# Five engines' work lists reordered, and the small PSUM banks dealt out again, in an attention-and-experts kernel

### What is the reference?

```python
bias = einsum('bijd,dh->bhij', y, Wb)                 # y = layernorm(x)
q, k, v = y @ Wq, y @ Wk, y @ Wv                      # 160 rows, 4 heads x 32
sim  = einsum('brihe,brjhe->brhij', q, k) * scale + bias[:, None]
attn = softmax(where(mask, sim, -1e9))
o    = einsum('brhij,brjhe->brihe', attn, v)
x    = x + (o * sigmoid(y @ Wg)) @ Wo
t    = layernorm(x)
probs = softmax(t @ router_w + router_b); top_p, top_i = top_k(probs, 2)
out  = x + sum_k top_p/sum(top_p) * (t @ expert_w + expert_b)[top_i]
```

### What was edited?

Each engine keeps the same operations, but their order in a step differs on GpSimd, ScalarE, VectorE and TensorE, some move to the neighbouring step (`exponent` and `keep_m` of ScalarE, `rest_max`, `sumsq2` and `share(5)` of VectorE, `og_low(0)`, `mix_rest(2)` and `mix_halves(3)` of GpSimd), and most users of the small banks sit in another bank. The bound N_CONST of a wait for constants in the first phase goes from 22 to 23.

```diff
@@ -196,7 +196,7 @@
                 body(i * 2 + first, first % 2)
                 body(i * 2 + (first + 1), 1 - first % 2)
 
-        N_MEMSET, N_CONST = 18, 22
+        N_MEMSET, N_CONST = 18, 23
         TAIL = 4
 
         def run_phase1(eng, step):
@@ -443,24 +443,24 @@
 
             def step(n, a):
                 b = 1 - a
+                if on(n - 4): mix_halves(n - 4, 3)
+                if on(n - 4): mix_rest(n - 4, 2)
                 if on(n - 4): mix_rest(n - 4, 3)
-                if on(n - 2): og_low(n - 2, 0)
                 if on(n - 4): mix_halves(n - 4, 4)
                 if on(n - 4): mix_rest(n - 4, 4)
                 if on(n - 4): residual(n - 4, a)
                 if on(n - 2): center(n - 2, a)
                 if on(n - 1): rinv_low(n - 1)
-                if on(n - 3): weigh_kept(n - 3, 2)
                 if on(n - 2): norm2(n - 2, a)
                 if on(n - 3): mix_halves(n - 3, 0)
+                if on(n - 3): weigh_kept(n - 3, 2)
                 if on(n - 2): low2(n - 2, a)
-                if on(n - 3): mix_halves(n - 3, 1)
                 if on(n - 3): mix_rest(n - 3, 0)
                 if on(n - 1): og_low(n - 1, 1)
+                if on(n - 3): mix_halves(n - 3, 1)
+                if on(n - 1): og_low(n - 1, 0)
+                if on(n - 3): mix_halves(n - 3, 2)
                 if on(n - 3): mix_rest(n - 3, 1)
-                if on(n - 3): mix_halves(n - 3, 2)
-                if on(n - 3): mix_halves(n - 3, 3)
-                if on(n - 3): mix_rest(n - 3, 2)
 
             run_steps(pool, step)
 
@@ -629,27 +629,27 @@
 
             def step(n, a):
                 b = 1 - a
-                if on(n): exponent(n, a, 0)
-                if later(n + 1): qk_high(n + 1, b, 0, 0, ps_m)
-                if on(n + 1): tanh_gate(n + 1, b, 1, ps_r)
-                if on(n - 4): keep_coef(n - 4, banks16[1])
-                if on(n): keep_v_rest(n, a, ps_o)
-                if on(n): keep_m(n, a, 1, ps_x)
-                if on(n + 1): tanh_gate(n + 1, b, 0, ps_o)
+                if on(n): keep_v_rest(n, a, ps_r)
+                if on(n + 1): tanh_gate(n + 1, b, 1, ps_x)
+                if on(n - 3): router_exp(n - 3)
                 if on(n - 1): rinv_high(n - 1)
-                if on(n - 3): router_exp(n - 3)
+                if on(n - 3): keep_expert(n - 3, 2, ps_x)
                 if on(n - 2): square2(n - 2, a)
-                if on(n - 3): keep_expert(n - 3, 2, ps_x)
+                if on(n + 1): tanh_gate(n + 1, b, 0, ps_r)
                 if on(n): exponent(n, a, 1)
-                if on(n): keep_v(n, a, ps_x)
+                if on(n): keep_v(n, a, ps_m)
+                if on(n - 2): high2(n - 2, a)
+                if later(n + 2): qk_high(n + 2, a, 1, 0, ps_m)
+                if on(n - 1): og_high(n - 1, 1)
+                if on(n + 1): keep_m(n + 1, b, 0, ps_r)
+                if on(n - 2): keep_xs2(n - 2, a, banks16[0])
+                if later(n + 2): qk_high(n + 2, a, 0, 1, ps_m)
                 if on(n - 1): og_high(n - 1, 0)
-                if on(n - 2): high2(n - 2, a)
-                if later(n + 2): qk_high(n + 2, a, 1, 0, ps_x)
-                if on(n + 1): keep_m(n + 1, b, 0, ps_m)
-                if on(n - 2): keep_xs2(n - 2, a, banks16[0])
-                if on(n - 1): og_high(n - 1, 1)
-                if later(n + 2): qk_high(n + 2, a, 0, 1, ps_x)
-                if later(n + 2): qk_high(n + 2, a, 1, 1, ps_r)
+                if later(n + 2): qk_high(n + 2, a, 1, 1, ps_x)
+                if on(n + 1): exponent(n + 1, b, 0)
+                if later(n + 2): qk_high(n + 2, a, 0, 0, ps_m)
+                if on(n - 3): keep_coef(n - 3, banks16[0])
+                if on(n + 1): keep_m(n + 1, b, 1, ps_r)
 
             run_steps(act, step)
 
@@ -954,47 +954,47 @@
 
             def step(n, a):
                 b = 1 - a
-                if on(n - 4): share(n - 4, 5)
-                if on(n - 3): sumsq2(n - 3, b)
-                if on(n - 2): normed(n - 2, 0, ps_x)
                 if on(n - 2): normed(n - 2, 1, ps_r)
+                if on(n - 4): weigh(n - 4, 0, ps_x)
                 if on(n - 4): weigh(n - 4, 1, ps_o)
-                if on(n - 4): weigh(n - 4, 0, ps_m)
+                if on(n - 2): normed(n - 2, 0, ps_r)
+                if on(n): row_max(n, 1)
+                if later(n + 1): qk_low(n + 1, b, 1, 0, ps_m)
+                if on(n - 1): invert(n - 1, ps_x)
                 if on(n - 4): share(n - 4, 6)
-                if on(n): rest_max(n)
+                if on(n - 4): weigh(n - 4, 3, ps_r)
                 if on(n - 4): share(n - 4, 7)
-                if on(n - 1): invert(n - 1, ps_r)
-                if later(n + 1): qk_low(n + 1, b, 1, 0, ps_x)
-                if on(n): row_max(n, 1)
-                if on(n - 4): weigh(n - 4, 3, ps_m)
                 if on(n - 3): logits(n - 3, ps_o)
-                if later(n + 1): qk_low(n + 1, b, 1, 1, ps_r)
                 if on(n - 3): route(n - 3, 1)
                 if on(n - 3): route(n - 3, 2)
-                if later(n + 1): qk_low(n + 1, b, 0, 1, ps_x)
+                if later(n + 1): qk_low(n + 1, b, 0, 1, ps_m)
                 if on(n - 3): route(n - 3, 3)
+                if later(n + 1): qk_low(n + 1, b, 1, 1, ps_x)
                 if on(n - 3): route(n - 3, 4)
                 if on(n - 3): route(n - 3, 5)
-                if on(n - 4): weigh(n - 4, 4, ps_r)
+                if on(n - 4): weigh(n - 4, 4, ps_o)
                 if on(n - 3): route(n - 3, 6)
                 if on(n - 3): route(n - 3, 7)
+                if on(n - 3): route(n - 3, 8)
+                if on(n - 1): gated(n - 1, b, 1, ps_x)
                 if later(n + 1): qk_low(n + 1, b, 0, 0, ps_m)
-                if on(n - 3): route(n - 3, 8)
-                if on(n - 1): gated(n - 1, b, 1, ps_o)
                 if on(n - 3): route(n - 3, 9)
                 if on(n - 3): route(n - 3, 10)
                 if on(n + 1): row_max(n + 1, 0)
+                if on(n - 3): route(n - 3, 11)
+                if on(n - 3): route(n - 3, 12)
+                if on(n - 2): attention_out(n - 2, a, ps_o)
+                if on(n - 3): share(n - 3, 1)
+                if on(n - 2): total2(n - 2, a)
+                if on(n - 3): share(n - 3, 2)
+                if on(n - 2): mean2(n - 2, a)
+                if on(n - 3): share(n - 3, 3)
+                if on(n + 1): rest_max(n + 1)
                 if on(n - 1): gated(n - 1, b, 0, ps_m)
-                if on(n - 2): attention_out(n - 2, a, ps_r)
-                if on(n - 3): route(n - 3, 11)
-                if on(n - 2): total2(n - 2, a)
-                if on(n - 3): route(n - 3, 12)
-                if on(n - 2): mean2(n - 2, a)
+                if on(n - 3): share(n - 3, 4)
+                if on(n - 2): sumsq2(n - 2, a)
+                if on(n - 3): share(n - 3, 5)
                 if on(n - 4): finish(n - 4, a, ps_m)
-                if on(n - 3): share(n - 3, 1)
-                if on(n - 3): share(n - 3, 2)
-                if on(n - 3): share(n - 3, 3)
-                if on(n - 3): share(n - 3, 4)
 
             run_steps(dve, step)
 
@@ -1268,38 +1268,38 @@
                 if not isinstance(n, int) or n == LOOP_END:
 
                     last[id(psS)] = max_done[1], n + 1
-                    last[id(ps_r)] = qkl_done[1][1], n + 2
-                    last[id(ps_m)] = prod_done[3], n - 3
                     last[id(ps_o)] = lg_done, n - 2
-                    last[id(ps_x)] = qkl_done[0][1], n + 2
+                    last[id(ps_r)] = prod_done[3], n - 3
+                    last[id(ps_m)] = qkl_done[0][1], n + 2
+                    last[id(ps_x)] = qkl_done[1][1], n + 2
                 if on(n): scores(n, a, 0)
-                if on(n - 4): experts(n - 4, a, 4, ps_r)
+                if on(n - 4): experts(n - 4, a, 4, ps_o)
+                if on(n): turn_max(n, 1, ps_r)
                 if later(n + 1): project_qk(n + 1, b, 0, 0, ps_m)
-                if on(n - 1): attend(n - 1, b, 1, ps_o)
-                if on(n + 1): project_gate(n + 1, b, 1, ps_r)
-                if on(n - 4): turn_coef(n - 4, ps_x, banks16[1])
+                if on(n - 1): attend(n - 1, b, 1, ps_x)
+                if on(n - 4): turn_coef(n - 4, ps_o, banks16[0])
                 if on(n + 1): max_scores(n + 1, b, 0)
-                if on(n): project_v_rest(n, a, ps_o)
+                if on(n): project_v_rest(n, a, ps_r)
                 if on(n - 1): attend(n - 1, b, 0, ps_m)
-                if on(n): turn_max(n, 1, ps_x)
-                if on(n - 2): project_out(n - 2, ps_r)
-                if on(n + 1): project_gate(n + 1, b, 0, ps_o)
+                if on(n + 1): project_gate(n + 1, b, 1, ps_x)
+                if on(n - 2): project_out(n - 2, ps_o)
+                if on(n + 1): project_gate(n + 1, b, 0, ps_r)
                 if on(n - 3): experts(n - 3, b, 2, ps_x)
+                if on(n): scores(n, a, 1)
```

(19 more changed lines are left out.)

### What does the profiler show before the change?

One profiled execution on the slowest core, in us unless ns is written; L12 is line 12 of the kernel. 1 busy time (PEld: TensorE's weight loads), 2 busy tenths in 40 slices (PEclk: granted clock), 3 DMA queues, 4 the chain that ended last, 5 costly groups with the idle time before them and its releaser, 6 DMA issues.

```text
span 899.2 us, 40916 instructions
## 1 busy us (share of the span) xinstructions
PE 818.6 (91%) x15532; PEld 543.4 (60%) x15532; DVE 778.2 (87%) x1818; ACT 501.9 (56%) x1049; POOL 645.3 (72%) x1029
## 2 busy tenths in 40 slices
PE   1999688999999999999999999999999999999643
PEld 1898346666666666666666666666666666666411
DVE  8998445999999999999999999999999999998754
ACT  3886345655655565565655556555565555665310
POOL 6994002587878778787778777777787877888776
PEclk9999999999999999999999999999999999999855
DMA  4563000011111001010010101100010100100000
GB/s 123 193 199 132 30 17 32 25 40 33 47 39 36 29 29 51 29 36 29 29 51 29 36 29 40 41 33 33 29 47 33 36 29 29 51 24 18 24 7 16
DMA packets 32461, 40.82 MB, mean 45 GB/s; under 512 B 6288, under 2 KB 27280, under 8 KB 32400
## 3 DMA queue, kind: packets, MB, share of 16 engines
q1 hardware_dynamic: 31920, 39.95, 13.6%
q10 hardware_dynamic: 480, 0.02, 0.0%
HBM read 13.74 MB, written 6.55 MB: 23 GB/s over the span
## 4 chain that ended last, share of the span: by engine, by line
PE 71%; POOL 10%; DVE 9%; issue 8%; ACT 1%; DVEq 0%; DMA 0%; POOLq 0%; ACTq 0%
PE psS L1117 12%; PE psS L1092 7%; PE psS L1124 5%; PE ps_r L1148 3%; POOL ln_s L375 3%; PE ps_o L1174 3%; PE ps_m L1174 2%; PE psS L1136 2%; PE ps_o L1177 2%; PE ps_m L1177 2%; PE psS L1097 2%; POOL xn L378 2%; PE ps_o L1008 2%; DVE prod L943 2%; POOL add L428 1%
## 5 line engine op out<-in xcount | busy, mean ns | idle before, releaser
L825 DVE TENSOR_REDUCE negm<-psS 128x12 f16<-128x1920 f32 x80 | 145.3, 1816 | 19.5 <-PE psS L1102 17.7
L428 POOL TENSOR_TENSOR add<-prod 128x256 f32<-128x256 f32 x160 | 116.1, 726 | 1.0 <-DVE prod L943 0.9
L433 POOL TENSOR_TENSOR add<-add 128x128 f32<-128x128 f32 x200 | 91.2, 456 | 5.0 <-issue 0.2
L375 POOL TENSOR_TENSOR ln_s<-ln_s,half 128x5 f32<-128x5 f32 (+1 forms) x60 | 86.2, 1437 | 8.0 <-DVE ln_s L737 7.3
L545 ACT ACTIVATE pt_a<-psS 128x1280 f32<-128x1280 f32 x40 | 49.5, 1238 | 71.1 <-PE psS L1126 71.1
L416 POOL TENSOR_TENSOR og_lo<-og,og_hi 128x320 f16<-128x320 f32 x80 | 63.3, 793 | 32.5 <-ACT og_hi L582 32.5
L394 POOL TENSOR_TENSOR xc<-x,ln_s 128x320 f32<-128x320 f32 x40 | 28.9, 722 | 79.0 <-DVE ln_s L874 79.0
L545 ACT ACTIVATE pt_b<-psS 128x1920 f32<-128x1920 f32 x40 | 70.8, 1771 | 17.0 <-PE psS L1136 16.9
L1117 PE MATMUL psS<-bt_hi,ident 128*128 128x320 f16 (+1 forms) x320 | 67.8, 334 | 8.7 <-issue 5.5
L435 POOL TENSOR_TENSOR ymix<-add 128x64 f32<-128x64 f32 x200 | 64.3, 321 | 15.7
L1092 PE MATMUL psS<-bm,ident 128*128 128x480 f16 (+1 forms) x320 | 68.4, 337 | 1.2 <-ACT pt_a L545 1.1
(11 more groups left out here) (287 smaller groups left out, 2950.4 us busy)
## 6 DMA issues: line engine op xcount, KB each, us to landing
xin<-in_x SPq DMA_DIRECT2D x20, 320.0 KB, 2.9
xs_all<-xs_pair SPq DMA_DIRECT2D x20, 320.0 KB, 2.5
xs_q<-xs_all SPq DMA_DIRECT2D x40, 160.0 KB, 2.1
xs_v<-xs_all SPq DMA_DIRECT2D x40, 160.0 KB, 2.1
xin<-in_x SPq DMA_DIRECT2D x40, 160.0 KB, 2.2
out<-res SPq DMA_DIRECT2D x40, 160.0 KB, 1.8
w_raw<-in_expert_w SPq DMA_DIRECT2D x2, 128.0 KB
eb_raw<-in_expert_b SPq DMA_DIRECT2D x15, 2.0 KB
```

Of the source, the lines that this page charges most:

```text
L375: pool.tensor_tensor(ln_s[a][:, 3, 0:w], ln_s[a][:, 2, 0:w], half[:, 0:w], ALU.pow).then_inc(own, 1)
L428: pool.tensor_tensor(add1[t % 2][:], prod_of(t)[:, 0:4, :], prod_of(t)[:, 4:8, :], ALU.add).then_inc(mix_step[t], 1)
L433: pool.tensor_tensor(add2[t % 2][:], add1[t % 2][:, 0:2, :], add1[t % 2][:, 2:4, :], ALU.add).then_inc(mix_step[t], 1)
L825: dve.tensor_reduce(negm[c][:, :, 0:slots], psS[:, :, 0:slots * N].rearrange("i h (s j) -> i h s j", s=slots), AX.X, ALU.max, negate=True) ...
```

### How fast was the old version?

| what | value |
|---|---|
| time, median of 3 runs | 902.15 us (900.57 to 903.08) |
| the profiled execution: its time, and its span | 900.99 us, 899.2 us |
| TensorE busy, share of the span | 818.6 us, 91% |
| VectorE busy | 778.2 us, 87% |
| GpSimd busy | 645.3 us, 72% |
| ScalarE busy | 501.9 us, 56% |
| chain that ended last: TensorE, GpSimd, VectorE, issue | 71%, 10%, 9%, 8% |
| VectorE from 400 to 500 us | 93.46 us busy |
| one `weigh` (VectorE, 128 x 512 from PSUM) | 685 ns |
| the `row_max` of three slots and of two | 2.16 us and 1.47 us |
| one `finish` (VectorE, into the result) | 0.49 us |

### What happened to the run time?

The kernel now needs 2.5% less time.

The kernel after took 878.81 us (median of 4 runs, 878.26 to 879.29), and the one before 901.50 us in the runs beside it and earlier: a ratio of 0.9748 with a 95% interval of 0.9736 to 0.9760. That is 22.7 us faster, three times the forecast 7 us and outside the forecast range of 882 to 908 us.

What follows compares the result with a forecast made beforehand. TensorE was taken to bound the main phase, so only idle time could go: 0.78 us a trip over 15 trips, 11.7 us, of which about 60%, 7 us, was counted, giving 895 us, range 882 to 908 us.

Steps and rivals of the forecast that it cites:

- waits at the loop's edge: TensorE's idle time once per two-step loop trip, between one step's second scores pass and the next's first: 0.78 us.
- The step that failed: Main phase: TensorE bounds it, busy 98.04 of 100 us; the change takes no work away, so only idle time can go.
- 60% of 0.78 us: Share of each trip's idle time expected to go, since VectorE keeps the loop's edge and normed feeds spread_inverse at once: 7 us.
- the wait for am: TensorE's turn_max waits for rest_max's result, about 0.25 us; rest_max a step earlier makes it ready long before.
- row_max would have 2 us more: row_sums now lies between max_scores and the next scores, giving VectorE's row_max (1.47 us) some 2 us more.
- The way to slower: Banks chain TensorE to late VectorE work: 0.4 us in some 38 steps adds 15 us, about 910 us; slower, chance 0.27.
- three new waits for late VectorE work: On TensorE: project_v waits for finish, turn_coef for weigh(4) (0.69 us long), a projection for invert; 0.4 us a step if they stop it.

### Why was the prediction wrong?

The forecast was 895 us: faster by 7 us, from waits at the loop's edge. The kernel took 878.8 us, 22.7 us faster. The direction was right and the size was not: waiting that the profile books as busy time, on VectorE and on TensorE, went too.

**The main cause.** In the kernel before, a step was a ring through two engines. TensorE ran from `scores` to spread_inverse, VectorE from its first `normed` to the last result that TensorE needs, and TensorE then started the next `scores`. The change took rest_max and two small operations on coefficients, share(6) and share(7), out of VectorE's part, and that part went from 6.07 to 5.21 us in a step without the loop's edge, waits for TensorE included. Most of the time of the three had been waiting for GpSimd: rest_max has 16 elements a partition and took 0.74 us, and it ended 29 to 33 ns after an operation of GpSimd in 22 cases of 22; where the change puts it, it takes 0.18 us. The cast of share(6) took 0.47 us in that step and ended 54 to 57 ns after one; in one run, where it began as GpSimd's operation was ending, it took 0.14. Moving rest_max, share(5) and share(7), on VectorE only, made the old kernel 9.7 us faster (891.62 against 901.30 us), the largest part that a single edit reproduced.

**The second cause**, worth about as much by the traces, is where TensorE's waits stand. Each `scores` and `max_scores` begins with two or three wait instructions about 0.11 us apart, which cost time even when they are met, unless long matmuls ahead of them hide it. While VectorE held the step this counted for little: seven such waits fewer made the old kernel 3.8 us faster, and the step without the loop's edge no shorter. In the kernel after TensorE's own list holds the step without the loop's edge: VectorE's invert waits for row_sums there, and starts 67 or 68 ns after its modelled end in 11 cases of 11. In this kernel six met waits put behind five matmuls of 64 columns cost 7.4 us (886.20 against 878.81); behind four matmuls of 512 columns they cost nothing (878.87). From `scores` to the end of row_sums TensorE takes 15.99 us in the kernel after. It took 16.29 us for the same operations in the old kernel with VectorE's three moves, max_scores ahead of row_sums and row_max ahead of invert, whose step without the edge was 18.11 us; this 0.30 us is what lies between 18.11 and 17.81. At expert_bias alone it is 0.33 us before against 0.15 after.

**The step that failed** was the first: TensorE is busy 98.04 of 100 us, "so only idle time can go", and the idle time recurs once per loop trip. Busy time contained the loss: the five matmuls of expert_bias are shown 0.32 us busy in both kernels, and the next matmul starts 0.33 us after the first of them before the change and 0.15 us after it; in all, the same 15532 matmuls are shown 818.6 us busy before and 802.0 after. And VectorE's 93.46 us of busy time were read as work, though they held rest_max's waiting for GpSimd. So I priced the difference between the two steps of a trip and took the shorter one, 18.19 us, for the floor. It went to 17.81 us.

**The loop's edge** was sized about rightly, at 60% of 0.78 us. The two steps of a trip differed by 0.78 us and now by 18.16 - 17.81 = 0.35; 15 trips have 14 crossings between them, and 0.43 us in each are 6.0 us, against the forecast 7. What was missing is 0.38 us in each of the 39 intervals between steps, 14.8 us. Together that is 20.8 us, as much as was measured between the first and the last `scores`. The reason given for the 60% was wrong, so that the size is partly luck: the rest of the edge was to stay on VectorE. But VectorE's share went (row_max ended 18.51 us into the edge step and 18.13 into the short one; invert now ends at 17.24 and 17.22), and what stays is TensorE's: from the router's start to `scores` it takes 0.58 us at the edge and 0.25 in the short step.

**That the wait for am would go** was right. But with rest_max alone moved a step earlier the old kernel took 897.72 us, only 4.0 us less: the waiting for GpSimd went over to share(7), which then took 0.65 us in place of 0.19.

**That row_max would have 2 us more** was right: after the change it ends 2.15 us ahead of the next `scores` (496.12 and 498.27 us of the trace), where it ended 0.06 us ahead. But it was not a gain by itself: the old kernel with max_scores ahead of row_sums and row_max ahead of invert, and nothing else, took 921.22 us, because invert then came too late for TensorE's last projection (it ended 18.19 us into a step that became 18.79 us long).

**The way to slower** named three new waits for late VectorE work. Together they were to stop TensorE 0.4 us a step. One came: before the last projection TensorE's weight loads wait for invert, 0.59 us in each of 22 steps by the profile, and about 0.27 us of it are lost to the matmuls. It did not add to the old time, because it took the place of the wait for row_max at the ring's end.

**What stays open.** Fewer waits on TensorE alone gave 3.8 us, VectorE's three moves 9.7 us, both 12.1 us. Adding to these that max_scores goes ahead of row_sums and row_max ahead of invert took the old kernel back to 895.7 us, with a longer step at the loop's edge. So some 10 of the 22.7 us were not reproduced by edits of the old kernel. The traces put them on TensorE's list, about 0.3 us a step, which come out only with VectorE's line, the cast of share(6) included, out of the way; this is read from the traces and was not run. What the new orders of GpSimd and ScalarE add was not separated.

### What carries over to other kernels?

Where two engines are both over 90% busy, draw the ring that closes a step and add up its pieces from the starts of instructions: 12.06 + 6.07 + 0.06 us told here what 98% busy could not. Draw it again for the changed kernel, where another ring may hold the step, as TensorE's own list with invert does here. Look in it for a small operation with a long duration, and see what the neighbouring engine ends just before it does; move that operation out of the ring, and make sure that its waiting does not pass to the next one. Put an engine's waits behind its long instructions.

### What did the runs show that was not expected?

- An operation of VectorE with both inputs in SBUF, and a cast of 80 columns from 32 to 16 bits, lasted until GpSimd's running operation ended: 0.74 us in place of 0.18, and 0.59 us on average in place of 0.35 (0.14 in one run, where the cast began as GpSimd's operation was ending). The waiting is booked as busy time.
- A wait that has long been met is not free on TensorE: 0.08 to 0.10 us an instruction behind short matmuls (three more behind five matmuls of 64 columns cost 0.24 us, one fewer there saved 0.10), none behind four matmuls of 512.
- A saving in one engine can vanish in a second one by way of a third: 0.11 us won by TensorE ahead of spread_inverse left rest_max's end at 15.21 us of the step, since GpSimd's operation still set it.
